# A selective scan's step: the fourth pair's multiply on GpSimd with three state buffers, and TensorE's order read-out, drive, quad of exponents

**Profile.** How to read it: one execution, slowest core, us unless ns; L and a number is a source line. 1 busy time by engine, 2 the same in 40 slices (tenths; PEclk the granted TensorE clock), 3 DMA queues, 4 the chain that set the end, 5 groups by cost and what they waited for, 6 DMA issues and landing times.

```text
span 2285.3 us, 41622 instructions
## 1 busy us (share of the span) xinstructions
PE 1997.3 (87%) x15732; PEld 1258.9 (55%) x15732; DVE 1430.2 (63%) x3744; ACT 897.7 (39%) x1526; POOL 190.5 (8%) x203
## 2 busy tenths in 40 slices
PE   4899897878876777899998549999999999979997
PEld 3577674555554555577675335444444444337776
DVE  5646446666576554332325739999999999943332
ACT  2444333444432343434433544444444444223332
POOL 1400000000001000000002410001001000000000
PEclk8899997888987888899999755555555555569999
DMA  5000021221202223000001541112111211200000
GB/s 179 1 1 0 0 61 40 61 61 23 84 0 61 62 61 66 23 1 0 0 1 49 150 86 43 41 44 45 41 47 40 48 42 43 79 31 5 5 5 5
DMA packets 172384, 93.33 MB, mean 41 GB/s; under 512 B 89312, under 2 KB 166032, under 8 KB 171408
## 3 DMA queue, kind: packets, MB, share of 16 engines
q1 hardware_dynamic: 171432, 91.08, 16.2%
q10 hardware_dynamic: 816, 0.39, 0.1%
HBM read 68.09 MB, written 22.96 MB: 40 GB/s over the span
## 4 chain that ended last, share of the span: by engine, by line
PE 47%; issue 26%; DVE 17%; DMA 5%; SPq 3%; POOL 2%; ACT 1%; DVEq 0%; POOLq 0%; ACTq 0%
PE bank L876 11%; PE bank L859 9%; PE bank L1296 6%; PE bank L1266 5%; DVE arena L1576 4%; PE bank L1282 4%; DVE arena L1569 3%; DVE arena L539 3%; DMA arena<-k_scr 2%; DMA arena<-arena 2%; PE bank L506 2%; PE bank L621 1%; SPq L778 1%; PE bank L1216 1%; PE bank L574 1%
## 5 line engine op out<-in xcount | busy, mean ns | idle before, releaser
L876 PEld LDWEIGHTS bank<-arena 128*128 128x128 f32 x3520 | 422.1, 198 | 56.6 <-issue 39.2
L876 PE MATMUL bank<-arena 128*128 128x128 f32 x3520 | 428.4, 282 | 16.1 <-DVE y L1094 14.5
L1402 ACT ACTIVATE arena<-bank 128x512 f32<-128x512 f32 x512 | 275.5, 596 | 372.0 <-PE bank L1266 371.5
L859 PE MATMUL bank<-normed_t,arena 128*128 128x512 f32 x896 | 412.3, 609 | 5.5 <-DVE arena L1023 4.4
L1569 DVE TENSOR_TENSOR arena<-arena 128x512 f32<-128x512 f32 x512 | 328.0, 681 | 37.5 <-ACT arena L1402 27.6
L1091 DVE SCALAR_TENSOR_TENSOR y<-bank,gates,y 128x128 f32<-128x128 f32 x480 | 135.1, 344 | 330.3 <-PE bank L876 327.9
L1576 DVE TENSOR_TENSOR arena<-bank,arena 128x512 f32<-128x512 f32 x512 | 328.0, 681 | 18.1 <-PE bank L1282 15.7
L1266 PEld LDWEIGHTS bank<-arena 18*128 18x128 bf16 x4096 | 200.6, 115 | 227.9 <-ACT arena L1402 150.1
L1266 PE MATMUL bank<-arena 18*128 18x64 bf16 x4096 | 264.5, 281 | 42.4 <-DMA arena<-dtp_scr 41.4
L1296 PE MATMUL bank<-arena 128*32 128x256 f32 x2048 | 276.8, 634 | 0.8 <-DVE arena L1576 0.8
L859 PEld LDWEIGHTS bank<-normed_t,arena 128*128 128x128 f32 x896 | 168.1, 195 | 187.7 <-issue 177.5
(11 more groups left out here) (282 smaller groups left out, 1940.5 us busy)
## 6 DMA issues: line engine op xcount, KB each, us to landing
arena<-q_scr SPq DMA_DIRECT2D x48, 192.0 KB
arena<-k_scr SPq DMA_DIRECT2D x48, 192.0 KB
arena<-dtp_scr SPq DMA_DIRECT2D x192, 48.0 KB
arena<-up_scr SPq DMA_DIRECT2D x128, 72.0 KB
arena<-bp_scr SPq DMA_DIRECT2D x128, 36.0 KB
arena<-in_f_up SPq DMA_DIRECT2D x2, 2048.0 KB
arena<-in_f_down SPq DMA_DIRECT2D x2, 2048.0 KB
q_scr<-arena SPq DMA_DIRECT2D x8, 384.0 KB, 2.5
```

The costliest lines, as they stand in the source:

```text
L859: pe.matmul(bank[:, u % 4, :], up[:, u * P:(u + 1) * P], normed_t[:, :], start=True, stop=True)\
L876: m = pe.matmul(bank[:, 4 + i % 2, t_ * D:(t_ + 1) * D], hidden(k, i, f, slice(t_ * P, (t_ + 1) * P)), down[:, (h0 + f) * D:(h0 + f + 1) * ...
L1402: act.activation(to, bank[:, fill_bank(f), :].rearrange("p (d x u) -> p x d u", d=8, u=2), ACT.Exp).then_inc(ss["decay"], 1)
```

**Timings so far.**

| what | value |
|---|---|
| median of three runs | 2287.57 us |
| the profiled execution's own time | 2287.12 us |
| its span | 2285.3 us |
| TensorE matmul busy | 1997.3 us (87%) |
| VectorE busy | 1430.2 us (63%) |
| ScalarE busy | 897.7 us (39%) |
| GpSimd busy | 190.5 us (8%) |
| mean granted TensorE clock | 0.777 of full speed |

**Reference program.**

```python
xz = x @ W_in
x_ssm, z = jnp.split(xz, 2, axis=-1)
...
x_conv = jax.nn.silu(jnp.transpose(xc, (0, 2, 1)))
ssm = x_conv @ W_x
Bm, Cm = ssm[..., :d_state], ssm[..., d_state:2 * d_state]
dt = jax.nn.softplus(ssm[..., -1:] + dt_bias)
A = -jnp.exp(A_log)
...
def step(h, inp):
    A_bar = jnp.exp(A[None] * dtt[:, :, None])
    h = A_bar * h + dtt[:, :, None] * Bt[:, None, :] * xt[:, :, None]
    yt = jnp.einsum('bdn,bn->bd', h, Ct)
    return (h, yt)
...
y = (y + D * x_conv) * jax.nn.silu(z)
return y @ W_out
```

**Patch.** The exponents of a chunk are computed in 8 quads instead of 16 twos: 32 matmuls in four row groups, four PSUM banks, one quad on every even step, none on odd ones. TensorE's order in a step is read-out, drive, quad. The multiply of the fourth pair's state goes to GpSimd, and that state rotates through three places instead of two; VectorE multiplies pairs 0 and 1 in one operation and pair 2 in another, then adds pair 3, pairs 0 and 1, and pair 2. To make room, C goes through DRAM and comes back a chunk at a time, the moving operand of the exponents has two buffers, and some small tiles share other tiles' space. GpSimd's other work is placed between its multiplies.

```diff
-EARLY = 15
...
-    "c_stat": 167936, "c_raw": 176192, "h": 180288, "gated": 188480, "gated_t": 189504, "xd_in": 190528, "zs_in": 191552,
+    "c_stat": 167936, "c_raw": 176192, "h": 176192, "dt_mov2": 184384,
...
-        logits = sb("logits", [P, TILES, E])
-        sel = sb("sel", [P, TILES, E])
-        work = sb("work", [P, TILES, E])
-        work2 = sb("work2", [P, TILES, E])
-        hot1 = sb("hot1", [P, TILES, E])
-        hot2 = sb("hot2", [P, TILES, E])
+        route = sb("route", [P, 2 * P])
+        logits, sel, work, work2, hot1, hot2 = (route[:, n * TILES * E:(n + 1) * TILES * E].rearrange("p (t e) -> p t e", e=E)
+                                                for n in range(6))
...
-        STORES = 2 + PAIR + PARTS
+        STORES = 3 + PAIR + PARTS
...
+        c_scr = nc.dram_tensor("c_scr", [PAIRS, P, SEQ], F32).ap()
...
-        dt_mov = at("dt_mov", [P, PAIRS * CH, DI // QD], BF16)
+        dt_movs = [at(n, [P, PAIRS * CH, DI // QD], BF16) for n in ("dt_mov", "dt_mov2")]
...
-        gated, gated_t = at("gated", [P, DI]), at("gated_t", [P, HALVES, P])
-        xd_in, zs_in = at("xd_in", [P, DI]), at("zs_in", [P, DI])
+        h_fourth = [hstate[:, 0, 3, :], route[:, 0:DI], hstate[:, 1, 3, :]]
+        def state(s_, of):
+            return h_fourth[s_ % 3] if of == 3 else hstate[:, s_ % 2, of, :]
+        gated, gated_t = normed_t[:, 0:DI], normed_t[:, DI:2 * DI].rearrange("p (h d) -> p h d", h=HALVES)
+        xd_in, zs_in = (normed[:, 2 * n:2 * n + 2, :].rearrange("p a d -> p (a d)") for n in range(2))
+        c_in = y[:, 2, :].rearrange("p (q a t) -> p q a t", q=2, a=PAIRS)
...
-        def fills_by(tt):
-            return 2 * min(FILLS // 2, -(-FILLS // 2 * (tt + 1) // EARLY))
-        def fill_place(f):
-            two, n = divmod(f % FILLS, 2)
-            pair_of_groups, kb = divmod(two, FILLS // QD)
-            return 2 * pair_of_groups + n, kb
-        def fill_bank(f):
-            return f % 4
+        QUADS = FILLS // QD
+        def quads_by(tt):
+            return min(QUADS, tt // 2 + 1)
...
-            def fill_two(f):
-                c = f // FILLS
-                if f == 0:
+            def fill_quad(k):
+                c, kb = divmod(k, QUADS)
+                if k == 0:
                     pe.wait_ge(ss["a_moved"], AS_MOVED)
-                for dd in range(8):
-                    for n in range(2):
-                        dg, kb = fill_place(f + n)
-                        if dd == 0:
-                            if kb == 0:
-                                pe.wait_ge(ss[f"dt_in{dg // 2}"], 2 * 16 * PARTS * (c + 1))
-                            if f >= 4:
-                                pe.wait_ge(ss["decay"], f - 3 + n)
-                        rows = slice(QUAD * dg, QUAD * dg + ROWS_K)
-                        m = pe.matmul(bank[:, fill_bank(f + n), dd * 64:(dd + 1) * 64], a_stat[rows, kb * 8 + dd, :],
-                                  dt_mov[rows, :, kb * 8 + dd].rearrange("r (t a) -> r a t", a=PAIRS),
-                                      start=True, stop=True)
-                        if dd == 7:
-                            m.then_inc(ss["arg"], 1)
+                if kb == 0:
+                    pe.wait_ge(ss["dt_in"], QD * 16 * PARTS * (c + 1))
+                for of in ((0, 1), (2, 3)) if c == 0 else ((0, 1, 2, 3),):
+                    for dd in range(8):
+                        for dg in of:
+                            if k and dd == 0:
+                                pe.wait_ge(ss["decay"], QD * (k - 1) + dg + 1)
+                            rows = slice(QUAD * dg, QUAD * dg + ROWS_K)
+                            m = pe.matmul(bank[:, dg, dd * 64:(dd + 1) * 64], a_stat[rows, kb * 8 + dd, :],
+                                          dt_movs[c % 2][rows, :, kb * 8 + dd].rearrange("r (t a) -> r a t", a=PAIRS),
+                                          start=True, stop=True)
+                            if dd == 7:
+                                m.then_inc(ss["arg"], 1)
...
-                                  hstate[:, s_ % 2, pair, :], start=tt == 0, stop=tt == CH - 1, skip_group_check=True)
+                                  state(s_, pair), start=tt == 0, stop=tt == CH - 1, skip_group_check=True)
...
-            for f in range(0, FILLS, 2):
-                fill_two(f)
+            for k in range(QUADS):
+                fill_quad(k)
...
                 if s_:
                     read_out(s_ - 1)
-                if c + 1 < NCH:
-                    for k in range(fills_by(tt - 1) if tt else 0, fills_by(tt), 2):
-                        fill_two((c + 1) * FILLS + k)
                 if s_ + 1 < SEQ:
                     drive(s_ + 1)
+                if c + 1 < NCH:
+                    for k in range(quads_by(tt - 1) if tt else 0, quads_by(tt)):
+                        fill_quad((c + 1) * QUADS + k)
...
-            def decays(f):
-                c, k = divmod(f, FILLS)
-                act.wait_ge(ss["arg"], f + 1)
-                if k == 0:
+            def decays(k, dg):
+                c, kb = divmod(k, QUADS)
+                act.wait_ge(ss["arg"], QD * k + dg + 1)
+                if kb == 0 and dg == 0:
                     if c >= 2:
                         act.wait_ge(ss["h"], 2 * CH * (c - 1))
                     else:
                         for q in range(2):
                             act.wait_ge(ss[f"st_u{q}" if c else f"st{q}"], 16 * (PARTS if c else STORES) * 2)
-                dg, kb = fill_place(f)
-                k8 = dg * (FILLS // QD) + kb
+                k8 = dg * QUADS + kb
                 to = decay[c % 2].rearrange("p a t d u -> p (a t) (d u)")[:, :, 16 * k8:16 * (k8 + 1)].rearrange("p x (d u) -> p x d u", u=2)
-                act.activation(to, bank[:, fill_bank(f), :].rearrange("p (d x u) -> p x d u", d=8, u=2), ACT.Exp).then_inc(ss["decay"], 1)
+                act.activation(to, bank[:, dg, :].rearrange("p (d x u) -> p x d u", d=8, u=2), ACT.Exp).then_inc(ss["decay"], 1)
...
             def readers(c, half):
                 lo = 8 * half
+                if half == 0:
+                    pool.wait_ge(ss["c_in"], 16 * (c + 1))
                 for b in range(PAIR):
                     n = slice(b * N_STATE, (b + 1) * N_STATE)
-                    at_ = c * CH + lo
                     if c or half or b:
                         pool.wait_ge(ss["cs"], 4 * c + 2 * half + b)
-                    pool.tensor_copy(c_diag[n, lo:lo + 8, :, b * CH], c_raw[n, :, at_:at_ + 8].rearrange("p a t -> p t a"))\
+                    pool.tensor_copy(c_diag[n, lo:lo + 8, :, b * CH], c_in[n, c % 2, :, lo:lo + 8].rearrange("p a t -> p t a"))\
...
+            def decay_pair(s_):
+                c, tt = divmod(s_, CH)
+                if s_ == 0:
+                    pool.wait_ge(ss["chain"], CHAIN * GROUPS + 1)
+                if tt == 0:
+                    pool.wait_ge(ss["decay"], QD * QUADS * (c + 1))
+                if s_ >= 3:
+                    pool.wait_ge(ss["y"], s_ - 2)
+                if tt in (0, 3, 15):
+                    pool.wait_ge(ss["cs"], 4 if c == 0 and tt < 15 else 4 * c + (2 if tt == 0 else 4 if tt == 3 else 6 if c + 1 < NCH else 4))
+                if s_:
+                    pool.wait_ge(ss["h3"], s_)
+                pool.tensor_tensor(state(s_, 3), state(s_ + 2, 3), decay[c % 2][:, 3, tt // 2, :, tt % 2], ALU.mult)\
+                    .then_inc(ss["ah3"], 1)
             readers(0, 0)
-            for c in range(NCH):
-                if c:
+            readers(0, 1)
+            for s_ in range(SEQ):
+                c, tt = divmod(s_, CH)
+                decay_pair(s_)
+                if c and tt == 2:
                     pool.wait_ge(ss["y"], CH * c)
-                readers(c, 1)
-                if c:
+                    pool.wait_ge(ss["ah3"], s_ + 1)
+                    readers(c, 1)
+                if c and tt == 10:
+                    rates(c - 1)
+                if c and tt == 12:
                     finish(c - 1)
-                if c + 1 < NCH:
+                if c + 1 < NCH and tt == 14:
                     pool.wait_ge(ss["y"], CH * c + 8)
-                    if c:
-                        pool.wait_ge(ss["t_add"], c)
+                    pool.wait_ge(ss["ah3"], s_ + 1)
                     readers(c + 1, 0)
...
+            for n in range(2):
+                dve.wait_ge(ss[f"st{n}"], 16 * STORES * 2)
             dve.memset(hstate[:, 1, :, :], 0.0).then_inc(ss["chain"], 1)
...
-                    dve.wait_ge(ss["decay"], FILLS * (c + 1))
+                    dve.wait_ge(ss["decay"], QD * QUADS * (c + 1))
                 if s_ >= 2:
                     dve.wait_ge(ss["y"], s_ - 1)
-                for n in range(2):
-                    of = slice(2 * n, 2 * n + 2)
+                for n, of in enumerate((slice(0, 2), slice(2, 3))):
                     if s_:
                         dve.wait_ge(ss["h"], 2 * s_ - 1 + n)
```

(75 more changed lines are left out.)

**Effect.** Slower: a run takes 1.0% more time than it did.

The kernel became a little slower: 2310.66 us, the median of five runs, against 2284.39 us, also of five (the 2287.57 us given earlier is the median of the first three of them). The ratio is 1.0102 with a 95% interval of 1.008 to 1.0125. The execution profiled after took 2300.14 us; the other four took 2309 to 2312 us. It had passed the blocks ahead of the scan about 10 us earlier than the one profiled before, so spans of whole executions are not compared here. Two things are: the time from the first to the last multiply of the scan, and the time per chunk, taken between the starts of VectorE's first multiply in a chunk and in the next.

The account below looks back on a forecast made before the run. VectorE bounds the scan; 51 us saved there is taken back by TensorE's quad ahead of the read-out and about 1 us of waiting per chunk, leaving about 41 us per chunk: 2293 us, range 2240 to 2360.

Parts of the forecast that it names:

- Slower by over 1%: Whole kernel: one of three outcomes, chance 0.36, beside within 1% at 0.37 and faster by over 1% at 0.27.
- VectorE is the bound, and a step falls from 2.4 to 2.2 us: Scan, VectorE: multiplies and adds occupy about 2.40 us per step; without the fourth pair's multiply a step becomes 2.2 us.
- On every second step the quad delays the read-out, so that two steps take 4.83 us against 4.80: Scan, TensorE: 0.6 + 0.85 (quad) + 1.08 + 2.2 + 0.1 = 4.83 us per two steps, against 4.80 before.
- ScalarE ends the last quad late, about 1 us of waiting per chunk: Chunk start: after the late eighth quad, ScalarE needs four exponents of about 0.55 us; some 1 us of waiting.
- GpSimd's multiply of the fourth pair takes 0.73 us and fits beside VectorE's adds: Scan, GpSimd: multiply interpolated at 0.73 us, about as long as VectorE's last two adds (0.93 us), so it should fit.
- The danger named, a late result on each step: Scan: GpSimd's multiply slips into VectorE's multiplies; 0.3 us on each step over what was saved, 2360 us; no chance given.
- A chunk stays at about 41 us: Scan, per chunk: step pairs and the waiting at its start make about 41 us, as before.
- 51 us would be saved if nothing else limited it: Scan, VectorE: 0.2 us per step times 256 steps saves 51 us, which TensorE then takes back.
- Replacing twos by quads was taken as neutral: Scan, TensorE: no gain counted for quads; 32 loads in 0.85 us, against 0.77 us for sixteen in two row groups.

**Why the prediction was right in its result, and which of its terms missed.**

The main cause: TensorE's new order, in which the quad of exponents stands behind the drive. With the old order put back and nothing else changed, the kernel took 2246.67 us instead of 2310.66. With the fourth pair's multiply on VectorE in both kernels, the order cost about 54 us (2274.65 to 2328.92 us). The kernel before takes 2284.39 us, so without the order the rest of the change is a gain of 37 us.

The order costs time in two ways. It holds up the read-outs that VectorE's multiply of two steps later waits for, and it makes the last quad of a chunk end late, so that ScalarE and then VectorE are late into the next chunk. The last step of a chunk and the first of the next took 6.40 us together, where the kernel before took 4.80. The 14 steps between took 36.56 us, where the kernel before took 36.59. So the held-up read-outs only ate what the rest of the change had gained there (33.27 us with the old order), and the net loss stands at the chunk's start. With the new order kept and the last four quads placed one step earlier, the kernel took 2280.92 us, 30 us less and no more than before the change.

The forecast was 2293 us, between 2240 and 2360, and measured were 2310.66 us. The time lies in the range and moved the way that the forecast did, but the forecast stood 5 us above the 2287.57 us known then, and the measured loss is 26 us. "Slower by over 1%" (0.36) came true by 0.02% and was not the likeliest of the three. Part of the nearness is luck, as errors to both sides cancelled: the gain of the quads (point 7) was left out, and so was part of what the new order costs (points 2 and 3).

1. *VectorE is the bound, and a step falls from 2.4 to 2.2 us.* Right as a bound. With the order put back, two steps took 4.44 us, 2.22 each, and VectorE did not wait between them.

2. *On every second step the quad delays the read-out, so that two steps take 4.83 us against 4.80.* The mechanism was right, and the 0.6 + 0.85 us from the ready state to the read-out was measured as 1.46 us. A term mis-sized was what follows the read-out: the prediction had 2.2 us of multiplies and adds. Measured were 2.34 us, from the start of the multiply to the end of the adds. After a wait the second operation has no earlier one to overlap with (1.00 us to the first add, 0.94 without a wait), and the last add's own end counts (1.34 us for the three, not 1.26). So two steps took 4.95 us. Left out was that two of the eight quads have a second piece of TensorE work behind them, ahead of the same read-out (0.69 us and 1.22 us of matmuls for the output of the chunk before). The steps behind those two took 3.31 and 3.84 us, and 2.44 and 2.97 us with the order put back. That is 1.7 of the 3.3 us that the held-up read-outs cost in the middle of a chunk.

3. *ScalarE ends the last quad late, about 1 us of waiting per chunk.* The wait was right in kind and too small. It was 1.35 us (20.3 us in 15 chunks), and behind it came 0.55 us that had been left out: released by the same exponential, VectorE and GpSimd multiply at the same moment and slow each other. Placing the last four quads one step earlier removed both and took 30 us from the kernel.

4. *GpSimd's multiply of the fourth pair takes 0.73 us and fits beside VectorE's adds.* Right: its median was 736 ns, and the adds never waited for it. The danger named, a late result on each step, came only at the chunks' starts, 1.24 us for the multiply. "SBUF — State Buffer" of the Trainium skill says, under "Who interferes with whom", that a VectorE instruction with two SBUF inputs contends with a GpSimd instruction that reads SBUF, and that one with at most one does not, outside the 2-port modes. The trace agrees: beside the adds, whose other input is in PSUM, GpSimd took 0.73 us; beside the multiplies, 1.24 us.

5. *A chunk stays at about 41 us.* It became 42.95 us. The sum behind this step was not closed: eight times 4.83 us and 1 us of waiting make 39.6 us, and of the 3 us by which a chunk exceeded 16 times 2.40 us in the kernel before (1.1 us of waits, the rest small operations on VectorE for the chunk before), about half was kept, without a reason. Kept in full they give 42.6 us, near what was measured. Some of the small operations do hide in the new waits: by the measured 4.95 us and 1.9 us at the chunk's start a chunk would be 41.5 us without them, so 1.5 us is left. No run parts how much each hides.

6. *51 us would be saved if nothing else limited it.* Too high. With the order put back, the fourth pair's move to GpSimd gave 28 us (2274.65 to 2246.67 us; 25 us by the scans alone). Its multiplies of 128x256 on VectorE took 472 ns on average against 411 ns at least, 15.5 us in 256 steps. More than half of that, 9 us, is the slowing at the chunks' starts, beside the fourth pair's own multiply on GpSimd; 4 us is in step 12, beside another GpSimd operation. Waits for the read-out and for ScalarE were 13.7 us from 1400 to 1960 us in that kernel, and 4.1 us with the multiply on VectorE.

7. *Replacing twos by quads was taken as neutral.* It is a gain in itself: with order and fourth pair put back a chunk took 40.22 us against 41.39. TensorE had been busy for 99% of the time from 1500 to 1600 us, and VectorE waited 15.2 us for it in 14 chunks; with quads it waited 4.1 us. The whole kernel gained less (0.9972 of the time, interval 0.9951 to 0.9992): the scan is 16 us shorter, the median under 5 us, so some 10 us went outside it. In the five other kernels with quads the scan and the median differ so by 4 to 5 us. The first exponents are not its place, since from the first exponential to the first multiply it is 17 us with and without the change. The path of C through DRAM may be; no run parts it.

**What to carry to other kernels.**

When a queue holds a long piece of work that nobody waits for soon, look at what stands behind it in the same queue. Here 32 small matmuls cost next to nothing ahead of the drive, where TensorE would have waited for the state anyway, and cost 54 to 64 us behind it, where a buffer's release waited for the read-out and the next chunk's decays for the last of them. Two such pieces in the same place add up: the two steps with a second piece took 0.87 us more each, the others at most 0.49 us. Work taken from the bounding engine pays only as far as the next chain allows: the same move gave 28 us in one order and 18 us in the other (25 and 20 us by the scans alone). And where an engine works in batches (four exponentials after each quad), leave the last batch of a stage its own length of lead.

**What the runs showed of the hardware.**

All of this is at a granted clock of 0.50 to 0.52, the lower level of 1.2 GHz.

- Four row groups load twice as fast as two. In the kernel before, the 16 loads of a two, on two row groups, took 0.77 us; the 32 loads of a quad, on four, took 0.79 us where no other matmul was under way. The estimate had been 0.85 us. "TensorEngine Tiling (Array Packing)" of the Trainium skill, under "Key Properties", states that different tiles can execute weight loads and matmuls in parallel. The traces agree, with those two numbers.
- The same quad takes longer behind the drive than ahead of it: 1.18 us instead of 0.79 us for its loads. It starts while the last of the drive's four matmuls, on 256 columns and one of the quad's row groups, is still to run (0.18 us before it). In the same order the one quad that had first waited 9.9 us for a DMA, and so had no matmul of the drive beside it, took 0.78 us. That the shared row group is the reason is argued. The read-out behind the quad starts 1.46 us after the state is ready instead of 0.59 us, so on that path a quad costs 0.87 us.
- A small GpSimd operation can double beside VectorE. The `t_rstd` operation on 128x1 took 0.55 us in the changed kernel, where it started 0.20 us before VectorE's multiplies, and 1.26 us with the order put back, where it started 0.16 us behind the start of the first of them (medians of 16).
